# Expert layer of a macaron block: first layer computed transposed, with the expert's weights copied tile by tile

**Trace summary.** The page is one execution under the profiler, slowest core; times in us unless marked ns, Lnnn a source line. Parts: engine busy times, 40 slices in busy tenths (PEclk is TensorE's granted clock), DMA queues, the critical chain, the costliest instruction groups (busy, mean ns, idle before and its releaser), DMA issues.

```text
span 703.9 us, 12218 instructions
## 1 busy us (share of the span) xinstructions
PE 643.5 (91%) x3620; PEld 381.8 (54%) x3620; DVE 519.6 (74%) x1215; ACT 478.8 (68%) x809; POOL 245.9 (35%) x370
## 2 busy tenths in 40 slices
PE   7648999999899999999999799999999989999991
PEld 6637988987333232333387323333333478898981
DVE  5824655765899999999737899999999544554653
ACT  4305655556799899999714699999999604555551
POOL 4477544451045434111100015521111111677451
PEclk9999999999999999999999899999999998999996
DMA  7849402005892110110063912211110510131413
GB/s 269 320 144 392 145 25 78 27 23 192 272 150 100 60 31 32 60 61 0 1 228 132 387 61 84 78 48 34 61 60 1 162 46 11 41 105 50 119 39 90
DMA packets 51937, 74.18 MB, mean 105 GB/s; under 512 B 5853, under 2 KB 36966, under 8 KB 50852
## 3 DMA queue, kind: packets, MB, share of 16 engines
q1 hardware_dynamic: 46884, 64.97, 29.8%
q0 software_dynamic: 4992, 8.45, 3.7%
HBM read 45.23 MB, written 29.98 MB: 107 GB/s over the span
## 4 chain that ended last, share of the span: by engine, by line
PE 81%; DVE 8%; issue 4%; DMA 3%; POOL 2%; ACT 1%; DVEq 0%; SPq 0%; POOLq 0%
PE ps L657 32%; PE ps L645 12%; PE ps L564 11%; PE ps L552 6%; PE ps L682 4%; PE ps L542 3%; PE ps L543 3%; PE ps L544 3%; PE ps L498 2%; DVE ef L1193 1%; PE ps L524 1%; PE ps L690 1%; POOL slots L1359 1%; DMA ks<-qk_parts 1%; PE ps L491 1%
## 5 line engine op out<-in xcount | busy, mean ns | idle before, releaser
L1193 DVE TENSOR_SCALAR_CACHE_REDUCE ef<-ps 128x1024 f32<-128x1024 f32 x256 | 307.0, 1214 | 11.5 <-PE ps L645 5.8
L868 ACT ACTIVATE ef<-ef,nmax 128x1024 f32<-128x1024 f32 x256 | 294.0, 1149 | 19.4 <-DVE ef L1193 13.3
L657 PE MATMUL ps<-ef,vs 128*64 128x512 f32 x1024 | 250.7, 611 | 1.5 <-issue 0.8
L1392 POOL TENSOR_TENSOR vs<-V,rsum 128x128 f32<-128x128 f32 x128 | 51.1, 399 | 266.0 <-DVE rsum L1199 266.0
L657 PEld LDWEIGHTS ps<-ef,vs 128*64 128x64 f32 x1024 | 63.4, 137 | 123.9 <-issue 110.4
L1367 POOL DMA_INDIRECT picked<-ysb,xs x92 | 90.2, 980 | 92.4 <-DVE ysb L1134 82.7
L645 PE MATMUL ps<-qs,ks 64*128 64x512 f32 x512 | 100.3, 449 | 8.4 <-DVE ef L1193 5.2
L645 PEld LDWEIGHTS ps<-qs,ks 64*128 64x128 f32 x512 | 40.9, 187 | 113.4 <-DVE ef L1193 102.3
L819 ACT ACTIVATE hts<-ps 128x512 f32<-128x512 f32 x92 | 54.8, 596 | 65.7 <-PE ps L552 65.7
L564 PE MATMUL ps<-e,hts 128*128 x736 | 98.0, 277 | 0.0
L564 PEld LDWEIGHTS ps<-e,hts 128*128 128x128 f32 x736 | 90.3, 193 | 0.1
(11 more groups left out here) (124 smaller groups left out, 579.1 us busy)
## 6 DMA issues: line engine op xcount, KB each, us to landing
qs<-qk_parts SPq DMA_DIRECT2D x32, 256.0 KB
ks<-qk_parts SPq DMA_DIRECT2D x32, 256.0 KB
xs<-slots SPq DMA_DIRECT2D x20, 258.0 KB, 5.3
b1bc<-b_rows SPq DMA_DIRECT2D x2, 2048.0 KB, 12.6
e<-in_w SPq DMA_DIRECT2D x2, 2048.0 KB, 11.5
yl<-picked SPq DMA_DIRECT2D x16, 256.0 KB, 3.8
qk_parts<-sthi SPq DMA_DIRECT2D x16, 256.0 KB, 2.1
qk_parts<-stlo SPq DMA_DIRECT2D x16, 256.0 KB, 2.4
```

Source lines behind the costliest of these rows:

```text
L657: last = nc.tensor.matmul(bank(6 + half)[x * VD:(x + 1) * VD, :], vs[:, t % VRING, x * VD:(x + 1) * VD], ef[:, (2 * t + x) % ERING, half * ...
L868: nc.scalar.activation(ef[:, c, :], ef[:, c, :], ACT.Exp, scale=-1.0, bias=nmax[:, c:c + 1], accum_out=esum[:, c:c + 1]).then_inc(s_exp, 1)
L1193: nc.vector.tensor_scalar(ef[:, c, :], bank(slot_bank(u), 2), -1.0, None, ALU.mult, ALU.min, accum_out=nmax[:, c:c + 1]).then_inc(s_max, 1)
```

**Timings so far.**

| What | Value |
|---|---|
| median of three runs | 709.28 us |
| the profiled execution's own time; its span | 705.64 us; 703.9 us |
| busy: PE, DVE, ACT, POOL | 643.5, 519.6, 478.8, 245.9 us |
| granted clock over the span, share of full | 0.977 |
| stage 0, from the first `hidden` to the last `output` | about 55.4 to 159.8 us of the span |
| loop 0; loop 1 (first to last score or product) | about 182 to 350; about 393 to 559 us |
| stage 1 | about 575 to 689 us |
| 60.00:120.00: PE busy, DVE busy | 58.60, 32.89 us |
| bias add L1123, DVE, 128x512 from PSUM | 689 ns, 92 times |
| bias add L1134, DVE, 128x128 from PSUM | 292 ns, 92 times |
| split of a quad L1106, DVE, 128x512 | 0.69 us, once a quad |

**Reference program.**

```python
x = x + 0.5 * ffn(_layernorm(x), Wr, br, W1, b1, W2, b2)
x = x + attn(_layernorm(x), query_proj, key_proj, value_proj, output_proj)
x = x + 0.5 * ffn(_layernorm(x), Wr, br, W1, b1, W2, b2)

# ffn: 8 experts, top 2 of each token, hidden width 512
for e in range(E):
    hmid = gelu(flat @ W1[e] + b1[e], approximate=False)
    y = hmid @ W2[e] + b2[e]
    out_acc = out_acc + we[:, None] * y
# attn: 16 heads, key width 16, value width 64
attn = softmax(sim * scale, axis=1)        # over the queries' axis n of sim[b, n, h, m]
```

**Patch.** The first layer now produces hidden units x tokens: the expert's weights, copied by VectorE to a ring of three buffers, are the stationary side, and the turned tokens are the moving side, both plain fp32. The bias becomes a broadcast column for each partition. The GELU's result is used by `output` as it stands, so `middle` and `copied` are gone, as are the split weights, their trips through DRAM, and the broadcast first biases. The hidden ring is four PSUM banks. Between the loops the second half's normalization moves out of loop 0 to behind it, the output projection comes ahead of the projections, set 2's scaling goes to GpSimd, and the second half's values have two banks in place of four. Of the warm-up matmuls two batches are gone, and the third is 20 of 128 columns in place of 20 of 512.

```diff
 # TensorE, stage
-                nc.tensor.matmul(o, thi[f][:, u, cols], e1lo[f][:, w], start=True, stop=False)
-                nc.tensor.matmul(o, tlo[f][:, u, cols], e1hi[f][:, w], start=False, stop=False)
-                nc.tensor.matmul(o, thi[f][:, u, cols], e1hi[f][:, w], start=False, stop=True).then_inc(s_h, 1)
-            def middle(J):
...
+                if J >= HRING:
+                    pe.wait_ge(s_pre, J - HRING + 1)
+                pe.wait_ge(s_wt, J + 1)
                 for mc in range(MC):
+                    last = nc.tensor.matmul(bank(J % HRING)[:, mc * P:(mc + 1) * P],
+                                            wt[f][:, J % WRING, mc * P:(mc + 1) * P],
+                                            xT[f][:, Q % 2, tt * P:(tt + 1) * P], start=True, stop=True)
+                last.then_inc(s_h, 1)
 # VectorE, stage
-            def low(Q):
...
+            def weights(J):
...
+                if J % STAGE == 0:
+                    dve.wait_ge(s_e1[f], 16)
+                if J >= WRING:
+                    dve.wait_ge(s_h, J - WRING + 1)
+                nc.vector.tensor_copy(wt[f][:, J % WRING, :], e1[f][:, bass.ds(expert[s][J % TILES] * M, M)]).then_inc(s_wt, 1)
...
-                bias = b1bc[:, bass.ds(expert[s][J % TILES] * M, M)]
-                nc.vector.tensor_tensor(pre[f][:, J % 2, :], bank(J % 2), bias, ALU.add).then_inc(s_pre, 1)
+                bias = bias1.rearrange("p e c -> p (e c)")[:, bass.ds(expert[s][J % TILES] * MC, MC)]
+                nc.vector.tensor_tensor(pre[f][:, J % 2, :].rearrange("p (c t) -> p c t", c=MC),
+                                        bank(J % HRING).rearrange("p (c t) -> p c t", c=MC),
+                                        bias.unsqueeze(2).broadcast_to([P, MC, P]), ALU.add).then_inc(s_pre, 1)
...
             def stage(f):
                 first = f * STAGE
+                for j in range(WRING - 1):
+                    weights(first + j)
                 for J in range(first, first + STAGE + 2):
                     if J < first + STAGE:
                         biased(J)
+                    if J + WRING - 1 < first + STAGE:
+                        weights(J + WRING - 1)
                     if J >= first + 2:
                         result(J - 2)
 # TensorE, loops and change of halves
-                    if b == 0 and t == first + SPB - 1:
-                        pe.wait_ge(s_max, HPB)
-                        for g in range(2):
-                            turned(1, g)
...
+            outproj(0, 0)
+            for g in range(2):
+                turned(1, g)
+            outproj(0, 1)
+            for u in range(UPB):
                 queries(UPB + u)
                 for v in VALUES[u]:
                     values(VPB + v)
+                if u == 4:
+                    for g in range(2):
+                        forward(2, g)
+                if u == 5:
+                    logits(2)
             values(VPB + 12)
             values(VPB + 13)
+            rank(2)
 # VectorE, change of halves
+            for g in range(2):
+                norm_statistics(1, g)
+            for g in range(2):
+                norm_scaled(1, g)
+            for g in range(2):
+                norm_low(1, g)
             for g in range(2):
                 residual(2, g)
                 route_statistics(2, g)
+            project(1, range(6))
+            route_pick(2)
             project(1, (6, 7))
 # warm-up
-            warm_up(WARM[0], below[:, :])
-            warm_up(WARM[1], below[:, :])
-            warm_up(WARM[2], e1hi0[:, 0:M])
+            warm_up(WARM, below[:, :])
```

More of the change, by code:

```diff
@@ L46 @@
 XRING, YRING = 10, 16
+HRING, WRING = 4, 3
 BLANK = 4 * N
@@ L53 @@
 LOGITS, PICKED, RANKED, PLACED, SENT = 2, 3, 5, 6, 4
-WARM = (30, 14, 20)
+WARM = 20
 BASE = 16512
@@ L124, in macaron_kernel @@
         xa0 = z.put("xa0", [P, 2, HT, RSB], F32)
-        at_bias = z.at
-        b1bc = z.put("b1bc", [P, E * M], F32)
-        yl1 = Zone(at_bias).put("yl1", [P, 2, HT, D], F32)
+        bias1 = z.put("bias1", [P, E, MC], F32)
+        yl1 = z.put("yl1", [P, 2, HT, D], F32)
         at_v = z.at
@@ L170, in macaron_kernel @@
         ysb0 = ze.put("ysb0", [P, YRING, D], F32)
-        e1raw = Zone(at_e).put("e1raw", [P, E * M], F32)
-        b2raw = Zone(at_o + 4 * E * M).put("b2raw", [P, D * E], F32)
-        b2row = Zone(at_o + 4 * E * M + 4 * D * E).put("b2row", [P, E * D], F32)
+        b2raw = zv.put("b2raw", [P, D * E], F32)
+        b2row = zv.put("b2row", [P, E * D], F32)
+        wt0 = zv.put("wt0", [P, WRING, M], F32)
         zq = Zone(at_q)
@@ L193, in macaron_kernel @@
         ze = Zone(at_e)
-        thi1 = ze.put("thi1", [P, 2, QT * P], F32R)
-        tlo1 = ze.put("tlo1", [P, 2, QT * P], F32R)
+        xT1 = ze.put("xT1", [P, 2, QT * P], F32)
         pre1 = ze.put("pre1", [P, 2, M], F32)
-        gel1 = ze.put("gel1", [P, 2, M], F32)
-        hts1 = ze.put("hts1", [P, 2, M], F32)
+        gel1 = ze.put("gel1", [P, HRING, M], F32)
+        wt1 = ze.put("wt1", [P, WRING, M], F32)
         yl2 = ze.put("yl2", [P, 2, HT, D], F32)
@@ L201, in macaron_kernel @@
         zw = Zone(at_w)
[L202 to L203 removed]
+        e11 = zw.put("e11", [P, E * M], F32)
         b2bc1 = zw.put("b2bc1", [P, D * E], F32)
[L206 to L208 removed]
+        xs, ysb, xT = (xs0, xs1), (ysb0, ysb1), (xT0, xT1)
+        pre, gel, wt = (pre0, pre1), (gel0, gel1), (wt0, wt1)
+        e1, e2, b2bc = (e10, e11), (e20, e21), (b2bc0, b2bc1)
         xa = (xa0, xa1, xa0, xa0)
@@ L226, in macaron_kernel @@
         s_fill, s_pat, s_ids = sem("s_fill"), sem("s_pat"), sem("s_ids")
-        s_e1 = [sem(f"s_e1_{i}") for i in range(4)]
-        s_e1hi, s_e1lo, s_e1d = sem("s_e1hi"), sem("s_e1lo"), sem("s_e1d")
-        s_e1b = sem("s_e1b")
+        s_e1 = [sem(f"s_e1_{f}") for f in range(2)]
         s_e2 = [sem(f"s_e2_{f}") for f in range(2)]
-        s_b1 = [sem(f"s_b1_{f}") for f in range(2)]
+        s_b1 = sem("s_b1")
         s_b2 = [sem(f"s_b2_{f}") for f in range(2)]
@@ L249, in macaron_kernel @@
         s_yd = [sem(f"s_yd{u}") for u in range(YRING)]
-        s_xt, s_thi, s_tlo, s_h, s_pre = (sem(n) for n in ("s_xt", "s_thi", "s_tlo", "s_h", "s_pre"))
-        s_gel, s_ht, s_hts, s_y, s_ysb = (sem(n) for n in ("s_gel", "s_ht", "s_hts", "s_y", "s_ysb"))
+        s_xt, s_xT, s_h, s_pre = (sem(n) for n in ("s_xt", "s_xT", "s_h", "s_pre"))
+        s_wt, s_gel, s_y, s_ysb = (sem(n) for n in ("s_wt", "s_gel", "s_y", "s_ysb"))
         n_st, n_mv, n_eps, n_rstd, n_xn, n_fwd, n_hi, n_lo = (
@@ L286, in logit_cols @@
         def logit_cols(s):
-            return bank((7, 6, 2, 7)[s])[:, 0:HT * E]
+            return bank((7, 6, 4, 7)[s])[:, 0:HT * E]
         def rank_cols(s):
-            return bank((7, 6, 7, 7)[s])[:, HT * E:(2 * HT + 1) * E]
+            return bank((7, 6, 5, 7)[s])[:, HT * E:(2 * HT + 1) * E]
         def forward_bank(s, g):
-            return ((4, 5), (0, 1), (2, 3), (7, 7))[s][g]
+            return ((4, 5), (0, 1), (4, 5), (7, 7))[s][g]
         def turned_bank(b, g):
@@ L446, in sync_program @@
             load_x(3)
-            for i in range(4):
-                sp.dma_start(e1raw[:, i * 2 * M:(i + 1) * 2 * M].rearrange("p (e n) -> p e n", e=2),
-                             w1[2 * i:2 * i + 2].rearrange("e p n -> p e n")).then_inc(s_e1[i], 16)
             sp.wait_ge(s_pat, 2)
             blank_slots(sp, 0)
+            sp.dma_start(bias1[:, :, :], b1.rearrange("e p c -> p e c")).then_inc(s_b1, 16)
             turn_biases(sp)
-            load_biases(sp, 0)
+            load_first(sp, 0)
             load_second(sp, 0)
@@ L535, in hidden @@
                 if tt == 0:
[L536 to L541, removed]
-                nc.tensor.matmul(o, thi[f][:, u, cols], e1lo[f][:, w], start=True, stop=False)
-                nc.tensor.matmul(o, tlo[f][:, u, cols], e1hi[f][:, w], start=False, stop=False)
-                nc.tensor.matmul(o, thi[f][:, u, cols], e1hi[f][:, w], start=False, stop=True).then_inc(s_h, 1)
-            def middle(J):
[L547 to L550, removed]
+                    pe.wait_ge(s_xT, Q + 1)
+                if J >= HRING:
+                    pe.wait_ge(s_pre, J - HRING + 1)
+                pe.wait_ge(s_wt, J + 1)
                 for mc in range(MC):
-                    last = nc.tensor.transpose(bank(2 + J % 2)[:, mc * P:(mc + 1) * P],
-                                               gel[f][:, J % 2, mc * P:(mc + 1) * P], ident)
-                last.then_inc(s_ht, 1)
+                    last = nc.tensor.matmul(bank(J % HRING)[:, mc * P:(mc + 1) * P],
+                                            wt[f][:, J % WRING, mc * P:(mc + 1) * P],
+                                            xT[f][:, Q % 2, tt * P:(tt + 1) * P], start=True, stop=True)
+                last.then_inc(s_h, 1)
             def output(J):
@@ L558, in output @@
                 f = s // 2
-                pe.wait_ge(s_hts, J + 1)
```

(96 more changed lines are left out.)

109 lines of the change are left out of this document (27 added, 82 removed).

**Effect.** Faster: a run takes 4.7% less time than it did.

The changed kernel takes 675.34 us, the median of four runs (672.1 to 676.52), against 708.52 us before (four runs, 704.4 to 710.56). The ratio is 0.9531, with a 95% interval of 0.9475 to 0.9588: faster by 33 us, 0.7 us outside the forecast range of 676 to 699. The profiled execution took 672.1 us, with a span of 670.3 us and a mean granted clock of 0.981.

The account below looks back on a forecast made before the run. TensorE was taken to bound the kernel in the two expert stages. Terms: 709.3 - 23 - 1 + 5 - 3.5 + 1 + 1 - 2 = 686.8, say 686 us, 8 times in 10 between 676 and 699 us.

Parts of the forecast that it names:

- what TensorE does for a tile: Expert stages: two output-like groups of 0.89 us make a tile 1.78 us in place of 2.03, 23 us over 92 tiles.
- the 5 us given back on VectorE: Some 25 tiles of both stages, beside two sums or half 0's norm: VectorE needs about 2.3 us, 5 us lost.
- tiles and stage ends: Expert stages: 23 us less over 92 tiles, and about 1 us less for a transpose and copy at each stage's end.
- The 2 us for loop 0 and the change of halves: Between halves: GpSimd's 2.12 us scaling wait goes, norm follows loop 0 partly hidden, two value banks stall a little; net 2 us less.
- The start: Stage 0: 1.69 us register loading and 0.69 us quad split leave the chain, first warm-up stops delaying routing; 3.5 us less.
- 1 us for the shorter warm-up: Stage 0's beginning: a shorter warm-up may cost 1 us at half clock.
- Stage 1 did begin later: Beginning of stage 1: it starts 1 us later, behind two weight copies.
- The strongest way to a slower kernel: Late VectorE holds tiles at 2.03 us or more; work behind loop 0 runs in series, 8 us longer: about 716 us; slower 0.05.

**Why the prediction was right in direction and too small.**

**The main cause is what TensorE does for a tile, and it was forecast right.** The forecast said that a tile would cost 2 x 0.89 = 1.78 us in place of 2.03, or 23 us over 92 tiles. Measured: 1.79 us from one hidden group to the next. Both stages together gained 24.4 us. With a fifth matmul of 0.22 us in each tile of the changed kernel, the tile took 2.01 us, the two stages together 15.5 us more and the kernel 20.7 (697.06 us against 676.32; some 5 of it lay outside the stages), so TensorE is what sets the pace. With the transposes alone left out of the kernel before, the tile took 1.59 us and the kernel 671.86 us in place of 707.53. The change is thus a trade on TensorE: 0.44 us of transposes out, 0.19 us of a dearer hidden layer in (0.89 us of fp32 in place of 0.70 us of split fp32r).

**The term that failed is the 5 us given back on VectorE.** The forecast held that about 25 tiles with sums or the norm beside them would need some 2.3 us on VectorE. It erred in two places. The weight copy was put at its upper bound of 0.69 us, and took 0.44 (0.42 at most times). And durations were added as if they stood end to end; in the trace they start 0.08 us earlier than that, so a tile with two sums takes 1.66 us on VectorE, below TensorE's 1.785. Behind a late load VectorE ran such tiles at 1.66 us and caught up, while TensorE's tiles with sums in stage 0 stayed at the plain tile's 1.79, or 2.22 with the turning of a quad. What VectorE did cost TensorE inside the stages was about 0.6 us in place of 5. The last tile of stage 0, with the norm of half 0 beside it, took 3.21 us where it took 3.07 before, 0.4 us more than the gain of a plain tile would have left. Three tiles at the first sums of stage 1 took 0.2 us more than plain ones (0.8 in a repetition of the changed kernel, where VectorE waited longer for the load of what it sums). The line of TensorE's wait in stage 0:

```profile
136.83 0.66 PE L488 MATMUL ps<-consts,xn 128*128 128x128 f32 x4 [0.71 <-DVE xlo L1025]
```

Both stages together gained 24.4 us, where tiles and stage ends alone were forecast at 24. With the weight copy made twice, tiles with two sums reached 2.0 us on VectorE and the kernel took 5.5 us more (681.87 against 676.32), in part behind a load that came late.

On the copy, the Trainium skill (VectorE: DVE Perf Modes, "The perf-mode tier table" with "Why PSUM operands drop a tier") says that a copy in fp32 from SBUF to SBUF runs in a mode of twice the pace of one that reads PSUM, since it can use both read ports. The trace agrees in direction, by a factor of 1.6: 0.42 us for 128x512 from SBUF, 0.68 to 0.69 for the value copies of the same size from PSUM.

**The 2 us for loop 0 and the change of halves were too few.** With the norm and the order between the loops put back as they were, the kernel took 682.61 us against 676.32, 6.3 us more: 4.2 in loop 0 and 1.9 behind it. In loop 0 VectorE's scans follow each other, and the 2.4 us of statistics between two of them cost the loop about 2 us. GpSimd's scaling cost 1.4 us and the turning 1.2. The 1.9 us behind the loop aren't shown to be the order's, since the granted clock stood near 0.50 there for 10 us, and the kernel before, with that order, took no longer than the changed one. The forecast counted the 2.12 us wait that the chain named, GpSimd's scaling, and not the statistics that VectorE itself did between two scans. It also charged the two value banks and the norm behind the loop; all of the norm but the turning (1.0 us) went under the output projection, since its scaling ended at 330.8 us and the projection's first half at 333.9. Loop 0 gained 5.6 us between the two first traces: 4.5 by these parts and 1.1 by its first products, which took 3.03 us before and 1.94 after. The latter is luck of the execution, for a repetition of the changed kernel lost it again.

**The start** was put at 3.5 us less, for the first quad's split, the register load and the warm-up ahead of the routing, and 1 us for the shorter warm-up was charged. The trace has 4.3 us less. The split and the register load are not where it lies: from the turning of the first quad to the first hidden matmul it was 2.70 us before (52.70 to 55.40) and 2.51 after (48.63 to 51.14), and 2.72 in a repetition of the changed kernel. The other 4.1 us lie ahead of that. With the warm-ups put back the first hidden matmul came 2.3 us later and the kernel took 676.47 us, within its noise of the changed kernel, so the first warm-up is worth 2.3 us at the start and it isn't shown that they reach the end. What is left ahead of the first quad stays open: the start also moved by 2.8 us in the kernel before (55.4 us and, with the same start, 52.6).

**Stage 1 did begin later**, by 2.7 us for the first bias add and not the 1 us that was charged, since the first copy stands behind all of VectorE's normalization:

```profile
557.42 2.05 PE L516 MATMUL ps<-xT,wt 128*128 128x128 f32 x8 [6.38 <-DVE wt L1043]
```

TensorE stood 6.38 us for the weights here. Before, its first hidden matmul came 0.3 us after the output projection. Stage 1 gained 10.9 us all the same: the kernel before had waited behind its first two tiles instead, and the end is without transposes (1.4 us from the last bias add to the last output matmul).

**The strongest way to a slower kernel** in the forecast was VectorE late in every tile, and the change of halves in series. Neither came: the change of halves took 44.6 us against 44.1, with the norm in it.

In sum the 23 + 1 us from the tiles and ends were right. The forecast gain was 22.5 us and the two traces differ by 33.6. The 11.1 us between them are 6.4 in the stages (the 5 given back on VectorE, and the 1 charged for stage 1's start, which it made good), 3.7 between the stages (5.7 in place of 2, with the 1.1 of luck) and 1.8 at the start, less 0.8 at the kernel's end. How narrowly the range was missed is chance as well: 675.34 us is 0.7 below it, and a repetition on another chip, 676.32 us, lies inside.

A new limit has come up that the forecast didn't name: GpSimd. Its 16 sends of set 3 take mostly 1.28 us each and begin 28.3 us after the last output projection, before as after, since the routing ahead of them got no shorter. The boundary in the changed kernel:

```profile
599.05 0.98 POOL L1276 DMA_INDIRECT slots<-xa,spos  x1 [0.30 <-issue]
```

```profile
602.22 3.01 SPq L330 DMA_DIRECT2D xs<-slots  x4
...
605.32 0.66 PE L499 MATMUL ps<-consts,xs 128*128 128x128 f32 x4 [1.38 <-DMA xs<-slots]
```

TensorE waits 1.38 us there, and it did not before. With a tile of 1.59 us in place of 1.79 (the kernel before without its transposes) stage 1 was no shorter, 103.5 and 103.6 us, while stage 0 took 82.6 us in place of 91.5. This suggests that a still shorter tile would bring its gain in stage 0 and little of it in stage 1; in the changed kernel itself it wasn't tried.

**What to carry to other kernels.**

Price a change of operand roles on the bounding engine by its own groups in the trace: four fp32 matmuls of 128 columns against three fp32r of 512 plus four transposes could be read off to 0.01 us. For an engine that becomes fuller, take the distances between starts and not the sum of durations. In a loop in which an engine runs without gaps, count every instruction put between its steps at nearly full length (2 of 2.4 us here), not only the wait that the chain names.

**What the runs showed that I had not expected.**

- Instructions of VectorE in a row start about 0.08 us before their forerunner's record ends (1.97 us of records in 1.66 us).
- The hidden layer of a tile costs 0.89 us as four fp32 matmuls of 128 columns, and 0.70 us as three split fp32r matmuls of 512: the plain form is dearer by a factor of only 1.27.
- Between two executions of one program loop 0 took 160.0 and 162.5 us. The difference was one pair of steps while the granted clock stood at 0.50. TensorE's waits ahead of it were nearly the same in both, five of at most 0.64 us where the clock held and of at most 0.85 us where it fell. In another kernel, behind a wait of 3.88 us for queries and keys, it read 0.50 from 171 us to past 182.
- The indirect sends of GpSimd take mostly 0.97 us with 0.30 between them, 1.28 us each, with tiles of 2.03, 1.79 and 1.59 us on TensorE alike. At 1.79 us a tile the last send is issued 48 us after stage 1 begins, and the tiles that need it are due 53 us after.
